# The FFN of the last two halves gets code of its own behind the last scan

## The edit

The main loop ends with the last scan (step 8). What was left of the last three halves is written out as one list for each engine, with the FFN of halves 6 and 7 (counted from 0, LAST = 7) in new code. It takes chunks by pairs (p = 0, 1 for half 6; 2, 3 for half 7): gate and up alternate between two pairs of PSUM banks, among them those of the scan inputs (dbx_ps) and of the state sums (y_ps); ScalarE applies SiLU as it drains the gate; product, block maxima, scale, rounding, scaling back, transposes and down run for each pair by itself, in SBUF that held the decays and states of the scans. For the last half, down goes into two banks, and statistics, normalisation and store are done in two parts. In VectorE's and GpSimd's lists the pairs stand between the layer norms of half 7; in TensorE's list transposes and down of half 6 stand ahead of the transpose of half 7's rounded x1.

```diff
+        LAST = HALVES - 1
+        bank_pairs = dict(g=g_ps, d=dbx_ps[:, :, :], y=y_ps[:, :, :])
+        t_gu_ps = [bank_pairs[n] for n in "gdgdygyg"]
+        t_step_ps = [bank_pairs[n].rearrange("p b m -> p (b m)") for n in "gdyg"]
+        t_hqT_ps = [bank_pairs[n][:, i % 2, 0:FPAD] for i, n in enumerate("ggddyygg")]
+        dA_flat = dA[:, :, :, :].rearrange("p a b t -> p (a b t)")
...
+        t_h = [ff_h[:, 2 * p:2 * p + 2, :].rearrange("p c m -> p (c m)") if p < 2 else
+               hs_flat[:, (p - 2) * PAIR:(p - 1) * PAIR] for p in range(4)]
+        t_q = [ff_q[:, 2 * p:2 * p + 2, :].rearrange("p c m -> p (c m)") if p < 2 else
+               hs_flat[:, p * PAIR:(p + 1) * PAIR] for p in range(4)]
+        t_n = [dA_flat[:, p * PAIR:(p + 1) * PAIR] for p in range(4)]
+        t_hqT = [hs_flat[:, 4 * PAIR + c * FPAD:4 * PAIR + (c + 1) * FPAD] for c in range(2 * CH)]
...
+        def t_down_ps(c):
+            return r_ps if c in (CH, CH + 1) else f_ps[:, :]
...
-            sp.wait_ge(stored, 16 * HALVES)
+            store(LAST - 2)
+            store(LAST - 1)
+            for i in range(2):
+                sp.wait_ge(out_ready, LAST + 1 + i)
+                sp.dma_start(out_halves[:, LAST:LAST + 1, 2 * i:2 * i + 2, :].rearrange("p a c m -> p (a c) m"),
+                             out_sb[:, 2 * i:2 * i + 2, :]).then_inc(stored, 16)
+            sp.wait_ge(stored, 16 * (HALVES + 1))
...
+            def t_silu_times_up(p):
+                pool.wait_ge(t_gu_drained, 2 * (p + 1))
+                G.tensor_tensor(t_h[p], t_h[p], t_q[p], ALU.mult).then_inc(t_hidden_ready, 1)
+            def t_scale_of_h(p):
+                pool.wait_ge(t_amax_ready, p + 1)
+                G.tensor_scalar(t_scale[p], t_amax[p], 1.0 / 6.0, 1e-12, ALU.mult, ALU.max).then_inc(t_scale_ready, 1)
+            def t_scale_back(p):
+                pool.wait_ge(t_rounded, p + 1)
+                G.tensor_tensor(blocks_of(t_q[p]), blocks_of(t_q[p]), to_blocks(t_scale[p]), ALU.mult)\
+                    .then_inc(t_hq_ready, 1)
+            rsqrt(LAST - 2, 2)
+            t_silu_times_up(0)
+            x_plus_beta(LAST)
+            t_silu_times_up(1)
+            t_scale_of_h(0)
+            t_scale_of_h(1)
+            rsqrt(LAST, 0)
+            rsqrt(LAST, 1)
+            t_scale_back(0)
+            scale_of_x1(LAST)
+            t_scale_back(1)
+            scale_back_x1(LAST)
+            rsqrt(LAST - 1, 2)
+            t_silu_times_up(2)
+            t_scale_of_h(2)
+            t_silu_times_up(3)
+            t_scale_of_h(3)
+            t_scale_back(2)
+            t_scale_back(3)
+            rsqrt(LAST, 2, 0, 2)
+            rsqrt(LAST, 2, 2, 4)
         @block.scalar
...
+            def t_drain_gate_up(c):
+                act.wait_ge(t_gu_filled, c + 1)
+                if c == CH:
+                    act.wait_ge(hc_ready, TILES)
+                at = c % 2 * FF
+                A.activation(t_q[c // 2][:, at:at + FF], t_gu_ps[c][:, 1, 0:FF], ACT.Copy)
+                A.activation(t_h[c // 2][:, at:at + FF], t_gu_ps[c][:, 0, 0:FF], ACT.Silu).then_inc(t_gu_drained, 1)
+            def t_step_of_h(p):
+                act.wait_ge(t_hn_ready, p + 1)
+                A.activation(t_step_ps[p][:, 0:PAIR], t_n[p], ACT.Square, scale=STEP_ROOT).then_inc(t_step_ready, 1)
+            def t_drain_hqT(c):
+                act.wait_ge(t_hqT_filled, c + 1)
+                A.activation(t_hqT[c], t_hqT_ps[c], ACT.Copy).then_inc(t_hqT_ready, 1)
...
+            t_drain_gate_up(0)
+            t_drain_gate_up(1)
+            drain_y(LAST, 0)
+            drain_y(LAST, 1)
+            t_drain_gate_up(2)
+            normalise_out(LAST - 2)
+            t_drain_gate_up(3)
+            t_step_of_h(0)
+            normalise_x1(LAST)
+            t_step_of_h(1)
+            step_of_x1(LAST)
+            for c in range(CH):
+                t_drain_hqT(c)
+            drain_x1qT(LAST)
+            for c in range(CH):
+                t_drain_gate_up(CH + c)
+            normalise_out(LAST - 1)
+            t_step_of_h(2)
+            t_step_of_h(3)
+            for c in range(CH):
+                t_drain_hqT(CH + c)
+            t_normalise_out(0)
+            t_normalise_out(1)
         @block.vector
         def _(dve):
...
+            def t_amax_of_h(p):
+                dve.wait_ge(t_hidden_ready, p + 1)
+                if p == 0:
+                    dve.wait_ge(hc_ready, TILES)
...
+            def t_inverse_h(p):
+                dve.wait_ge(t_scale_ready, p + 1)
+                dve.wait_ge(t_gu_drained, (3, 4, 7, 8)[p])
+                link(V.reciprocal(t_inv[p], t_scale[p]))
...
+            token_moments(2)
+            gate(LAST, 0)
+            gate(LAST, 1)
+            t_amax_of_h(0)
+            t_amax_of_h(1)
+            stats_r(LAST)
+            token_moments(0)
+            centre_r(LAST)
+            t_inverse_h(0)
+            sum_s(LAST)
+            stats_s(LAST)
+            token_moments(1)
+            t_inverse_h(1)
+            t_scaled_h(0)
+            t_scaled_h(1)
+            t_add_step(0)
+            t_round(0)
+            amax_of_x1(LAST)
+            t_add_step(1)
+            scaled_x1(LAST)
+            t_round(1)
+            add_step_x1(LAST)
+            round_x1(LAST)
+            stats_out(LAST - 1)
+            token_moments(2)
+            t_amax_of_h(2)
+            t_inverse_h(2)
+            t_scaled_h(2)
+            t_amax_of_h(3)
+            t_add_step(2)
+            t_round(2)
+            t_inverse_h(3)
+            t_scaled_h(3)
+            t_add_step(3)
+            t_round(3)
+            t_stats_out(0)
+            t_stats_out(1)
...
+            def t_gate_up(c):
+                if c == 0:
+                    pe.wait_ge(x1qT_ready, LAST)
+                    pe.wait_ge(hqT_ready, CH * (LAST - 1))
+                elif c == 1:
+                    pe.wait_ge(scanned, 2 * TILES)
+                elif c == CH:
+                    pe.wait_ge(x1qT_ready, LAST + 1)
+                elif c == CH + 1:
+                    pe.wait_ge(t_hqT_ready, 2)
+                else:
+                    pe.wait_ge(t_gu_drained, c - 1)
+                for n in range(2):
+                    last = T.matmul(t_gu_ps[c][:, n, 0:FF], x1qT[:, c % CH * P:(c % CH + 1) * P],
+                                    ffn_wT[:, n * FF:(n + 1) * FF], start=True, stop=True)
+                last.then_inc(t_gu_filled, 1)
...
+            def t_down(p):
+                if p == 2:
+                    pe.wait_ge(x1qT_ready, LAST + 1)
+                elif p == 3:
+                    pe.wait_ge(out_ready, LAST)
+                if p >= 2:
+                    at = CH // 2 * (p - 2) * P
+                    T.matmul(t_down_ps(2 * p)[:, at:at + 2 * P], ident[:, :], x1_ring[:, LAST % 2, at:at + 2 * P],
+                             start=True, stop=False, skip_group_check=True)
+                pe.wait_ge(t_hqT_ready, 2 * (p + 1))
+                for c in (2 * p, 2 * p + 1):
+                    for j in range(FC):
+                        w = P if j < FC - 1 else FREM
+                        last = T.matmul(t_down_ps(c)[:, c % CH * P:(c % CH + 1) * P], t_hqT[c][0:w, j * P:(j + 1) * P],
+                                        down_wT[0:w, j, :], start=False, stop=(j == FC - 1), skip_group_check=True)
+                if p > 0:
+                    last.then_inc(down_filled, 1)
+            sum_states(TILES - 3, 1)
+            x1q_transposed(LAST - 1)
+            down(LAST - 2, 0)
+            sum_states(TILES - 2, 0)
+            down(LAST - 2, 1)
+            sum_states(TILES - 2, 1)
+            t_gate_up(0)
+            out_bias(LAST)
+            residual(LAST)
+            t_gate_up(1)
+            sum_states(TILES - 1, 0)
+            sum_states(TILES - 1, 1)
+            t_gate_up(2)
+            turn_y(LAST)
+            t_gate_up(3)
+            out_proj(LAST, 0)
+            out_proj(LAST, 1)
+            for c in range(CH):
+                t_hq_transposed(c)
+            down_residual(LAST - 1)
+            t_down(0)
+            t_down(1)
+            x1q_transposed(LAST)
+            for c in range(CH):
+                t_gate_up(CH + c)
+            t_hq_transposed(CH)
+            t_hq_transposed(CH + 1)
+            t_down(2)
+            t_hq_transposed(CH + 2)
+            t_hq_transposed(CH + 3)
+            t_down(3)
```

More of the change, by code:

```diff
@@ L186, in mamba_fp4_ffn_kernel @@
         rows_loaded = sem("rows_loaded")
+        t_gu_filled = sem("t_gu_filled")
+        t_gu_drained = sem("t_gu_drained")
+        t_hidden_ready = sem("t_hidden_ready")
+        t_amax_ready = sem("t_amax_ready")
+        t_scale_ready = sem("t_scale_ready")
+        t_hn_ready = sem("t_hn_ready")
+        t_step_ready = sem("t_step_ready")
+        t_stepped = sem("t_stepped")
+        t_rounded = sem("t_rounded")
+        t_hq_ready = sem("t_hq_ready")
+        t_hqT_filled = sem("t_hqT_filled")
```

(91 more changed lines are left out.)

## The computation

```python
xz = x @ in_proj_w.T + in_proj_b;  x_main, z = split(xz)
xc = silu(causal_conv(x_main, 4 taps) + conv_b)
B, C, dt = split(xc @ x_proj_w.T + x_proj_b);  delta = softplus(dt)
h[t] = exp(A * delta[t]) * h[t-1] + delta[t] * B[t] * xc[t]     # 256 channels x 16 states
y = (sum_n h * C + D * xc) * silu(z)
r = y @ out_proj_w.T + out_proj_b + x
x1 = layernorm(x + layernorm(r) * gamma + beta)
# the FFN: q() scales each block of 16 by max|v|/6 and rounds to 0, .5, 1, 1.5, 2, 3, 4, 6
hid = silu(q(x1) @ q(w_gate).T) * (q(x1) @ q(w_up).T)           # 352 wide
out = layernorm(x1 + q(hid) @ q(w_down).T)
```

## Where the time went without the edit

| | |
|---|---|
| time, median of 3 runs | 673.23 us (671.87 to 676.22) |
| profiled execution: its own time, its span | 670.96 us, 669.2 us |
| busy share: TensorE, VectorE, GpSimd, ScalarE | 90%, 70%, 73%, 57% |
| last scan ends | 590.85 us |
| from there to the end of the span | 78.4 us |

### Its profile

How to read it: one execution, slowest core, us unless ns; L and a number is a source line. 1 busy time by engine, 2 the same in 40 slices (tenths; PEclk the granted TensorE clock), 3 DMA queues, 4 the chain that set the end, 5 groups by cost and what they waited for, 6 DMA issues and landing times.

```text
span 669.2 us, 10999 instructions
## 1 busy us (share of the span) xinstructions
PE 603.3 (90%) x4270; PEld 502.2 (75%) x4270; DVE 471.4 (70%) x703; ACT 384.5 (57%) x645; POOL 487.1 (73%) x356
## 2 busy tenths in 40 slices
PE   6899999999999999999999999999988898892614
PEld 3468887978798888888797979888888788771403
DVE  3488878677669855996589766985599569936431
ACT  2666465846494749475775758484846382424332
POOL 1266878687769976997689886997699879954322
PEclk9799999999999999999999999999999999997767
DMA  3611311221122211421033202121032100000000
GB/s 91 241 44 67 95 65 64 97 80 64 64 79 82 80 64 31 146 80 64 17 97 104 94 24 82 64 79 64 27 134 80 64 17 17 1 1 16 0 16 16
DMA packets 24530, 43.65 MB, mean 65 GB/s; under 512 B 5554, under 2 KB 19358, under 8 KB 20382
## 3 DMA queue, kind: packets, MB, share of 16 engines
q1 hardware_dynamic: 24478, 42.96, 18.8%
HBM read 40.58 MB, written 2.37 MB: 64 GB/s over the span
## 4 chain that ended last, share of the span: by engine, by line
PE 76%; POOL 9%; DVE 7%; issue 4%; ACT 2%; DMA 0%; SPq 0%; POOLq 0%; ACTq 0%; DVEq 0%
PE dbx_ps L1140 29%; PE y_ps L1163 13%; PE f_ps L1059 7%; PE gr_ps L1212 6%; POOL hc L445 4%; PE f_ps L1242 3%; DVE hs L861 2%; PE y_ps L1156 2%; POOL ff_h L485 2%; PE f_ps L1105 2%; PE gr_ps L1225 2%; PE gr_ps L1193 2%; PE f_ps L1094 1%; PE gr_ps L1180 1%; PE y_ps L1171 1%
## 5 line engine op out<-in xcount | busy, mean ns | idle before, releaser
L445 POOL TENSOR_TENSOR hc<-hs,C_rep 128x1024 f32<-128x1024 f32 x128 | 303.4, 2372 | 93.9 <-DVE hs L861 55.6
L1140 PEld LDWEIGHTS dbx_ps<-sel_B,x_tok 128*128 128x128 f32 x2048 | 255.3, 192 | 62.6 <-issue 35.4
L1140 PE MATMUL dbx_ps<-sel_B,x_tok 128*128 128x128 f32 x2048 | 276.0, 278 | 10.2 <-DVE hs L861 9.8
L861 DVE TENSOR_TENSOR_SCAN hs<-dA,h_last,dbx_ps 128x512 f32<-128x512 f32 x128 | 163.0, 1276 | 64.4 <-PE dbx_ps L1140 61.7
L861 DVE TENSOR_TENSOR_SCAN hs<-dA,dbx_ps 128x512 f32<-128x512 f32 x128 | 155.4, 1216 | 63.2 <-PE dbx_ps L1140 59.7
L611 ACT ACTIVATE dA<-dt_rep,A_neg 128x512 f32<-128x512 f32 x256 | 172.3, 715 | 44.3 <-DVE hs L861 27.6
L1163 PE MATMUL y_ps<-ident,hc 128*128 128x128 f32 x1024 | 146.0, 273 | 0.2 <-POOL hc L445 0.2
L1163 PEld LDWEIGHTS y_ps<-ident,hc 128*128 128x128 f32 x1024 | 118.6, 141 | 2.1 <-issue 1.2
L434 POOL TENSOR_SCALAR_AFFINE_SELECT sel_B<-Bdt_tok 128x2048 f32<-128x2048 f32 x32 | 65.2, 2038 | 0.1
L1059 PE MATMUL f_ps<-xT,conv_wT 128*128 128x512 f32 x112 | 58.4, 608 | 0.0
L651 ACT ACTIVATE ff_q<-gr_ps 128x352 f32<-128x352 f32 x32 | 14.8, 464 | 66.4 <-PE gr_ps L1212 66.1
(11 more groups left out here) (175 smaller groups left out, 666.3 us busy)
## 6 DMA issues: line engine op xcount, KB each, us to landing
C_rep<-C_dram SPq DMA_DIRECT2D x32, 1024.0 KB, 4.6
x_front<-in_L_attn_x_dram SPq DMA_DIRECT2D x8, 256.0 KB, 2.8
x_epi<-in_L_attn_x_dram SPq DMA_DIRECT2D x8, 256.0 KB, 2.9
out_dram<-out_sb SPq DMA_DIRECT2D x8, 256.0 KB, 2.3
dt_rep<-dt_dram SPq DMA_DIRECT2D x7, 256.0 KB, 4.8
hs<-in_L_attn_in_proj_w_dram SPq DMA_DIRECT2D x1, 256.0 KB, 2.8
C_dram<-ssm_rows SPq DMA_DIRECT2D x8, 32.0 KB, 2.6
ff_h<-in_L_ffn_w_down_dram SPq DMA_DIRECT2D x1, 176.0 KB, 2.3
```

Source lines behind the costliest of these rows:

```text
L445: G.tensor_tensor(hc[:, j % HC_RING, :, :], hs[:, j % H_RING, :].rearrange("p (m t) -> p m t", m=BLKS), C_rep[:, n:n + 1, :].broadcast_to( ...
L861: V.tensor_tensor_scan(h, dA[:, j % DA_RING, m, :], dbx_ps[:, m, :], first, ALU.mult, ALU.add)\
L1140: last = T.matmul(dbx_ps[:, m, c * P:(c + 1) * P], x_tok[:, g % 2, c, m * P:(m + 1) * P], sel_B[:, j // GROUP % SEL_RING, n % GROUP * CH + ...
```

## Expected

It took the kernel's end to be one serial chain hopping between engines, with TensorE at about half clock; savings of 3.2 + 1.4 + 4 + 2 + 1, about 12 us, gave 661.0 us, range 656.5 to 666.0.

## Timing with the edit

Change in run time: -2.4%.

The kernel became faster: 657.92 us (657.46 to 658.98, 4 runs) beside 672.79 us for the kernel before, measured along with it: 14.9 us less. The measured ratio is 0.9759 with a 95% interval of 0.9721 to 0.9798, that is 2.4% or 16 us; the quotient of the two medians, 0.978, lies inside the interval. The profiled execution took 657.68 us, its span is 656.0 us, against 670.96 and 669.2 before.

A forecast was written before the change was run, and what follows sets the result against it.

The forecast's parts named there:

- one chain of hops: Behind the last scan: work hops between engines, little runs beside it, TensorE's clock falls to about half; durations come straight off.
- Two pairs of banks for gate and up: Last half's gate and up: alternating bank pairs leave four matmul groups of 1.47 plus one drain, about 6 us; 3.2 saved.
- SiLU at the drain: Last half's gate: SiLU happens as the banks are drained instead of in one pass over everything; 1.4 us saved.
- The rounding chain by pairs: Last half, product to scaling back: 14.0 us becomes 12.5, and the first pair starts about 2.5 before the last drain; 4 saved.
- The last half's rounded x1: Before the last half's gate and up: x1 about 4 us sooner, but TensorE does the earlier half's down first; about 2 remain.
- The end in two parts: Last half's down, statistics and normalising: only the second part stays exposed, 2.5 us, up to 1.5 lost to half clock.
- in-order queues eat the gain: Last half: layer norms held behind the earlier half's pairs, gate-up at half clock; 674 us, no separate chance (within 1%: 0.10).

## Looking back

### Why the prediction was right

The prediction was 661.0 us in a range of 656.5 to 666.0, faster; measured were 657.92. It had about 12 us saved; the traces have 13.7 behind the last scan, the medians 14.9. Main cause: the FFN of the last half, a serial chain behind the last scan, became a pipeline of two pairs of chunks. With that half alone put back to the old manner at its new place (one pair of banks, SiLU behind the last drain, whole passes, end in one part), 13.0 of the 13.7 us saved behind the last scan came back (0.6 of them ahead of that half's gate and up, in a down that met the half clock for longer), and the kernel took 0.9955 of the time before instead of 0.9759. What the other half's FFN, moved ahead and by pairs, is worth by itself lies between 0.7 us (the traces) and 3.0 (the times).

- **The end of the kernel is one chain of hops, so durations there come straight off the time.** Right in the main: TensorE was idle from 641 to 654 us before, at a granted clock of 0.51, and the end of the kernel put back into one part alone cost 4.0 us where its stretch had shrunk by 3.5. Not everywhere, as the fourth point shows.
- **Two pairs of banks for gate and up save 3.2 us, SiLU at the drain 1.4.** Right in size: that stretch went from 10.53 to 5.85 us, 4.7. In part this was luck: the prediction put four groups of 1.47 us and the drain of the last at "about 6 us", but with that drain's 0.46 and 0.36 us in the kernel before they add up to 6.7, which saves 2.5. The rest came because groups that wait for no drain follow each other every 1.2 us. One pair of banks alone put back cost 4.1, of which 1.2 was one matmul group that met the half clock. SiLU at the drain was not tried alone.
- **The rounding chain by pairs saves about 4 us.** Right in size: 14.07 to 10.53, 3.5. The first pair took 8.9 us where 8 were forecast, and the second ran 3.9 behind it. Whole passes alone put back delayed the last scaling back by 4.1 us, and the end by 6.8. The pairs pay a second time, which the prediction did not have: they spread TensorE's work for the first pair into the time in which the second is being rounded.
- **The last half's rounded x1 is done some 4 us sooner, and 2 remain, because TensorE first does the other half's down.** Right: it was done 31.8 instead of 36.0 us behind the last scan, and gate and up started 38.4 instead of 40.4 behind it. But a sooner start there need not reach the end: with x1's transpose and gate and up put ahead of that down, they started 4.5 us sooner still and the end came 0.3 sooner, as gate and up met the half clock and the other half's statistics and rsqrt, which that edit had moved behind them, stood in the chain.
- **The end in two parts is worth 2.5 us, less up to 1.5 for the half clock, so 1.** This was the term mis-sized: it is worth 3.5 us by the two traces (13.36 to 9.90 from the last scaling back), and 4.0 when put back alone. The 2.5 was right: down, statistics and normalising went from 2.7, 3.4 and 1.5 us to 1.6, 2.8 and 0.8, together 2.4. The deduction was wrong. The kernel before had paid the half clock too (its transposes there ran at 0.50), and now the first pair's transposes, residual and down pay it mostly in the shadow of the second pair's rounding (down 2.50 us), while the second pair's down behind them ran at full clock in 1.62. So the time from the last scaling back to down shrank from 3.0 to 2.3 us, and from the last normalising to the end, with the store halved, from 2.7 to 2.3. With TensorE kept busy ahead of it, the end was 0.8 us shorter still in the trace: that is what the half clock still takes.
- **Against it: in-order queues eat the gain, 674 us.** It did not happen. Queue order cost where it was foreseen, but the last half's layer norms did not fall behind (their x1 was done 4.2 us sooner), and its gate and up ran at full clock (1.00). The Trainium skill, "PSUM — Partial Sum Buffer", section "Engine vs sequencer instructions", says that ScalarE, VectorE and GpSimd are strict first-in first-out and that matmuls start and complete in program order. The trace agrees: the second pair's transposes waited 0.87 us behind the first pair's down with their data ready, and 3.55 with whole passes.

### What to carry to other kernels

Where a kernel ends in one serial chain, look for stages to split in two and for waits for a bank to take away: here most of that came straight off the time. The parts overlap, so their prices do not add up: put back one at a time, one pair of banks, whole passes and the end in one part cost 4.1, 6.8 and 4.0 us, 15.0 in sum (1.2 of it one group at the half clock); put back together, and the SiLU with them, 13.0. Let the first part run on TensorE, whose clock has fallen, while the second part is still on other engines: then most of the slow clock is paid in the shadow (0.8 us was left here). A piece that starts sooner is worth little if work moved behind it comes back on the same queues: 4.5 us at the start of gate and up became 0.3 at the end.

### What the runs showed of the hardware

The moment at which TensorE's clock rises again is not fixed by the program. The same 24 matmuls of the other half's down, behind the same transposes and residual, took 3.30, 3.40, 3.55, 3.69, 4.00 and 4.17 us in six traces whose programs are alike up to there (3.30 to 4.00 on one chip; granted clock 0.85 in the mean over the first of these times, 0.65 over the last), and everything behind them shifts by up to 0.9 us. The Trainium skill, "TensorE: Matmul & The Clock Gate", section "What's actually happening", says that the clock has two levels and that the number of slow matmuls before it rises differs between runs of one kernel; these rows agree.

Transposes took the full clock too: six of them 1.54 us at clock 0.50 and 0.87 at 1.00, behind matmuls added to keep TensorE busy. The Trainium skill, "TensorE: Matmul & The Clock Gate", section "Part 4: PE-mode transpose", says that the full clock does not engage for them. Here they ran at it once other matmuls had brought it, and the measurement decides; whether transposes by themselves would bring it, no run here shows.

The clock can fall between short matmul groups in one profiled execution and not in another with the same groups and waits: 2.63 us against 1.45 for the fourth gate and up group through one pair of banks. Why was not found, nor whether it differs between runs of one kernel.
